# Where the roots of LayerNorm's statistics are computed: spread over attention's turns, and three groups of images in front of the recurrence

## What was changed

`finish_stats_alone` takes `parts`, so that its chain can be done in four pieces, and `beside`, called at each of its waits. The chain for tiles 20 to 31 goes from turn 10 into turns 5 to 8, one part in each. For m1 the first chain covers tiles 0 to 15, in parts in turns 26 to 29, and the second, in turn 37, tiles 16 to 27. m1 begins in turn 34. The images for the recurrence get three chains: tiles 0 to 11 in step 5, 12 to 23 in step 8 with the scalings of images 4 and 5 between its operations, and 24 to 31 in step 10 with ScalarE's square root and a reciprocal. GpSimd's copy of the bias moves from the start of the block to m0's fifth step.

```diff
@@ -139,32 +140,43 @@
     dve.wait_ge(sem, base + 7)
 
 
-def finish_stats_alone(dve, s, tiles, n, sem, base):
+def finish_stats_alone(dve, s, tiles, n, sem, base, parts=(0, 1, 2, 3), beside=None):
 
     mean_even, mean_odd = s.raw[:, tiles, 1], s.raw[:, tiles, 4]
     diff, var, quarter, root = (s.tmp[:, j, tiles] for j in range(4))
     whole = mybir.dt.int32
-    dve.tensor_tensor(diff, mean_even, mean_odd, ALU.subtract).then_inc(sem, 1)
-    dve.tensor_tensor(s.mean[:, tiles], mean_even, mean_odd, ALU.add).then_inc(sem, 1)
-    dve.tensor_tensor(var, s.raw[:, tiles, 2], s.raw[:, tiles, 5], ALU.add).then_inc(sem, 1)
-    dve.wait_ge(sem, base + 3)
-    dve.scalar_tensor_tensor(quarter, diff, 0.25, diff, ALU.mult, ALU.mult).then_inc(sem, 1)
-    dve.tensor_scalar(var, var, 1.0 / n, LN_EPS, ALU.mult, ALU.add).then_inc(sem, 1)
-    dve.tensor_scalar(s.mean[:, tiles], s.mean[:, tiles], 0.5, None, ALU.mult).then_inc(sem, 1)
-    dve.wait_ge(sem, base + 6)
-    dve.tensor_tensor(var, var, quarter, ALU.add).then_inc(sem, 1)
-    dve.wait_ge(sem, base + 7)
-    dve.tensor_scalar(root.bitcast(whole), var.bitcast(whole), 1, None, ALU.logical_shift_right).then_inc(sem, 1)
-    dve.wait_ge(sem, base + 8)
-    dve.tensor_scalar(root.bitcast(whole), root.bitcast(whole), -1.0, float(0x5f3759df), ALU.mult, ALU.add).then_inc(sem, 1)
+
+    def wait(count):
+        if beside is not None:
+            beside(dve)
+        dve.wait_ge(sem, base + count)
+
+    if 0 in parts:
+        dve.tensor_tensor(diff, mean_even, mean_odd, ALU.subtract).then_inc(sem, 1)
+        dve.tensor_tensor(s.mean[:, tiles], mean_even, mean_odd, ALU.add).then_inc(sem, 1)
+        dve.tensor_tensor(var, s.raw[:, tiles, 2], s.raw[:, tiles, 5], ALU.add).then_inc(sem, 1)
+        wait(3)
+        dve.scalar_tensor_tensor(quarter, diff, 0.25, diff, ALU.mult, ALU.mult).then_inc(sem, 1)
+        dve.tensor_scalar(var, var, 1.0 / n, LN_EPS, ALU.mult, ALU.add).then_inc(sem, 1)
+        dve.tensor_scalar(s.mean[:, tiles], s.mean[:, tiles], 0.5, None, ALU.mult).then_inc(sem, 1)
+        wait(6)
+        dve.tensor_tensor(var, var, quarter, ALU.add).then_inc(sem, 1)
+    if 1 in parts:
+        wait(7)
+        dve.tensor_scalar(root.bitcast(whole), var.bitcast(whole), 1, None, ALU.logical_shift_right).then_inc(sem, 1)
+        wait(8)
+        dve.tensor_scalar(root.bitcast(whole), root.bitcast(whole), -1.0, float(0x5f3759df), ALU.mult, ALU.add).then_inc(sem, 1)
     for turn in range(3):
-        dve.wait_ge(sem, base + 9 + 3 * turn)
-        dve.tensor_tensor(diff, root, root, ALU.mult).then_inc(sem, 1)
-        dve.wait_ge(sem, base + 10 + 3 * turn)
-        dve.scalar_tensor_tensor(quarter, diff, -0.5, var, ALU.mult, ALU.mult).then_inc(sem, 1)
-        dve.wait_ge(sem, base + 11 + 3 * turn)
-        dve.scalar_tensor_tensor(s.rstd[:, tiles] if turn == 2 else root, quarter, 1.5, root, ALU.add, ALU.mult).then_inc(sem, 1)
-    dve.wait_ge(sem, base + 18)
+        if turn + 1 in parts:
+            wait(9 + 3 * turn)
+            dve.tensor_tensor(diff, root, root, ALU.mult).then_inc(sem, 1)
+            wait(10 + 3 * turn)
+            dve.scalar_tensor_tensor(quarter, diff, -0.5, var, ALU.mult, ALU.mult).then_inc(sem, 1)
+            wait(11 + 3 * turn)
+            dve.scalar_tensor_tensor(s.rstd[:, tiles] if turn == 2 else root, quarter, 1.5, root, ALU.add, ALU.mult)\
+               .then_inc(sem, 1)
+    if 3 in parts:
+        dve.wait_ge(sem, base + 18)
 
 
 def build(nc, A):
@@ -712,22 +724,45 @@
         joined, joined_kept, gn_stats = sem("gn_joined"), sem("gn_joined_kept"), sem("gn_stats")
         N_BANK = (bank[4], bank[7])
         gn_rows = [work[:, i // 8, i % 8 * 2 * C:(i % 8 + 1) * 2 * C].rearrange("p (h c) -> p h c", c=C) for i in range(IMAGES)]
-        gn_finished = {6: (slice(0, 16), 0), 8: (slice(16, 24), 18), 9: (slice(24, 28), 36), 10: (slice(28, 32), 54)}
-        gn_scaled = {6: range(0, 4), 7: range(4, 8), 8: range(8, 12), 9: range(12, 14), 10: range(14, 16)}
-        gn_moved = {7: range(0, 4), 8: range(4, 8), 9: range(8, 12), 10: range(12, 16)}
-
-        def scale_images(dve, n):
-
-            if n in gn_finished:
-                tiles, base = gn_finished[n]
-                dve.wait_ge(m1["measured"], tiles.stop // 4)
-                finish_stats_alone(dve, stats, tiles, C, gn_stats, base)
-            for i in gn_scaled.get(n, ()):
+        gn_var, gn_dev = sem("gn_var"), sem("gn_dev")
+        gn_scaled = {6: range(0, 3), 7: range(3, 4), 9: range(6, 10), 10: range(10, 12)}
+        gn_moved = {6: range(0, 2), 7: range(2, 4), 8: range(4, 6), 9: range(6, 10), 10: range(10, 16)}
+        gn_last = slice(24, 32)
+
+        def scale_half(dve, i, h):
+
+            t = i * HALVES + h
+            return dve.tensor_scalar(gn_rows[i][:, h, :], x[:, t, :], stats.mean[:, t:t + 1],
+                                     stats.rstd[:, t:t + 1], ALU.subtract, ALU.mult)
+
+        def scale_images(dve, images):
+
+            for i in images:
                 for h in range(HALVES):
-                    t = i * HALVES + h
-                    op = dve.tensor_scalar(gn_rows[i][:, h, :], x[:, t, :], stats.mean[:, t:t + 1],
-                                           stats.rstd[:, t:t + 1], ALU.subtract, ALU.mult)
+                    op = scale_half(dve, i, h)
                 op.then_inc(normed_ready, 1)
+
+        def finish_images(dve, n):
+
+            if n == 5:
+                dve.wait_ge(m1["measured"], 3)
+                finish_stats_alone(dve, stats, slice(0, 12), C, gn_stats, 0)
+            if n == 8:
+                halves = iter([(i, h) for i in (4, 5) for h in range(HALVES)])
+
+                def one_half(dve):
+                    for i, h in itertools.islice(halves, 1):
+                        op = scale_half(dve, i, h)
+                        if h:
+                            op.then_inc(normed_ready, 1)
+
+                dve.wait_ge(m1["measured"], 6)
+                finish_stats_alone(dve, stats, slice(12, 24), C, gn_stats, 18, beside=one_half)
+            if n == 10:
+                dve.wait_ge(m1["measured"], quads)
+                finish_group_start(dve, stats, gn_last, C, 36, gn_stats, gn_var)
+                finish_group_end(dve, stats, gn_last, 36, gn_stats, gn_dev, 0)
+                scale_images(dve, range(12, 16))
 
         def turn_images(pe, n):
 
@@ -745,6 +780,9 @@
         def place_images(act, n):
 
             for i in gn_moved.get(n, ()):
+                if i == 12:
+                    act.wait_ge(gn_var, 1)
+                    act.activation(stats.tmp[:, 3, gn_last], stats.tmp[:, 1, gn_last], ACT.Sqrt).then_inc(gn_dev, 1)
                 act.wait_ge(image_turned, i // 2 * 2 + 2)
                 for h in range(HALVES):
                     first = i % 2 * TOK + h * P
@@ -755,20 +793,24 @@
                 op.then_inc(image_placed, 1)
 
         m1_stats, measured = sem("m1_stats"), sem("at_measured")
-        m1_finished = {34: (slice(0, 24), 0), 37: (slice(24, 28), 18), 40: (slice(28, 32), 36)}
+        m1_finished = {26 + part: (slice(0, 16), 0, (part,)) for part in range(4)}
+        m1_finished |= {37: (slice(16, 28), 18, (0, 1, 2, 3)), 40: (slice(28, 32), 36, (0, 1, 2, 3))}
         m0 = mlp_steps("m0", 0, x, N2_G, N2_B, bank[0:1], bank[5:8], bank[4:5])
         m0_in_front = {0: range(0, 9), 2: (9,), 3: (10,)}
         m0_sum, m0_var, m0_dev = sem("m0_sum"), sem("m0_var"), sem("m0_dev")
         at_first, at_rest = slice(0, 20), slice(20, 32)
 
-        def finish_tiles(dve, tiles, base):
-
-            dve.wait_ge(m0["measured"], tiles.stop // 4)
-            finish_stats_alone(dve, stats, tiles, C, s_sum, base)
-            dve.scalar_tensor_tensor(offset[:, tiles], stats.mean[:, tiles], -1.0, stats.rstd[:, tiles], ALU.mult, ALU.mult)               .then_inc(offset_ready, 1)
+        def finish_tiles(dve, tiles, base, parts=(0, 1, 2, 3)):
+
+            if 0 in parts:
+                dve.wait_ge(m0["measured"], tiles.stop // 4)
+            finish_stats_alone(dve, stats, tiles, C, s_sum, base, parts)
+            if 3 in parts:
+                dve.scalar_tensor_tensor(offset[:, tiles], stats.mean[:, tiles], -1.0, stats.rstd[:, tiles], ALU.mult, ALU.mult)\
+                   .then_inc(offset_ready, 1)
 
         values_blank = sem("at_blank")
-        m1_behind = {35: (0,), 36: (1,), 37: (2,), 39: (3,), 40: range(4, quads + 3)}
+        m1_behind = {34: (0,), 35: (1,), 36: (2,), 38: (3,), 39: (4,), 40: range(5, quads + 3)}
         with nc.Block() as block:
             @block.sync
             def _(sp):
@@ -778,13 +820,14 @@
 
             @block.gpsimd
             def _(pool):
-                pool.wait_ge(loaded["attn"], counts["attn"])
-                pool.tensor_copy(bias[:, :, :], bias_raw[:, :, :].rearrange("p m h -> p h m")).then_inc(prepared, 1)
 
                 def step(k, turn, live):
                     odd = turn % 2
```

(19 more changed lines are left out.)

## The program it belongs to

```python
def _layernorm(x, w, b):
    m = jnp.mean(x, axis=-1, keepdims=True)
    v = jnp.mean(jnp.square(x - m), axis=-1, keepdims=True)
    return (x - m) * jax.lax.rsqrt(v + LN_EPS) * w + b
...
# first layer's tail: MLP "m0"
m = jax.nn.gelu(h2 @ w1 + b1, approximate=False) @ w2 + b2
...
# second layer: attention per window, then MLP "m1"
attn = jnp.einsum('bhnd,bhmd->bhnm', q, k) * scale + bias
attn = jax.nn.softmax(attn, axis=-1)
out = jnp.einsum('bhnm,bhmd->bhnd', attn, v)
x = shortcut + (out @ proj_w + proj_b)
m = _layernorm(x, ln2_w, ln2_b)
x = x + jax.nn.gelu(m @ mlp_w1 + mlp_b1, approximate=False) @ mlp_w2 + mlp_b2
...
# third layer: the recurrence reads the normalised images
xn = _layernorm(x, ln_g, ln_b)
```

## Where the time went without the edit

| | before |
|---|---|
| median of 3 runs | 1062.33 us (1057.53 to 1062.93) |
| the profiled execution: its time, its span | 1060.9 us, 1058.9 us |
| granted TensorE clock, mean | 0.982 |
| TensorE busy | 967.3 us, 91% |
| VectorE busy | 579.7 us, 55% |
| ScalarE busy | 470.4 us, 44% |
| GpSimd busy | 289.7 us, 27% |

### Profiler output for the unedited kernel

One profiled execution on the slowest core, in us unless ns is written; L12 is line 12 of the kernel. 1 busy time (PEld: TensorE's weight loads), 2 busy tenths in 40 slices (PEclk: granted clock), 3 DMA queues, 4 the chain that ended last, 5 costly groups with the idle time before them and its releaser, 6 DMA issues. The chain is left out here.

```text
span 1058.9 us, 48906 instructions
## 1 busy us (share of the span) xinstructions
PE 967.3 (91%) x21430; PEld 709.5 (67%) x21430; DVE 579.7 (55%) x2280; ACT 470.4 (44%) x1448; POOL 289.7 (27%) x704
## 2 busy tenths in 40 slices
PE   4999989979999797899999999999999999887898
PEld 3999867757777575666666666666666666575566
DVE  5544573587777757445544554444555455575441
ACT  0212355567887546444444444344444444422153
POOL 1000021278888410111111111233333333310020
PEclk9999999999999898899999999999999999999999
DMA  6400000000000000000000000000000000032201
GB/s 228 125 1 1 1 24 1 2 2 2 3 2 3 2 1 1 17 22 27 21 27 22 22 27 21 27 21 22 27 22 27 16 5 4 4 103 41 41 16 45
DMA packets 21310, 27.14 MB, mean 26 GB/s; under 512 B 9807, under 2 KB 19273, under 8 KB 20969
## 3 DMA queue, kind: packets, MB, share of 16 engines
q1 hardware_dynamic: 17894, 20.85, 7.0%
q10 hardware_dynamic: 3204, 3.17, 1.2%
HBM read 20.66 MB, written 1.57 MB: 21 GB/s over the span
## 5 line engine op out<-in xcount | busy, mean ns | idle before, releaser
L1173 PE MATMUL bank<-gru_w,x_norm_t 128*16 128x96 f32 x4096 | 154.1, 247 | 0.0
L1283 ACT ACTIVATE scratch<-bank 128x96 f32<-128x96 f32 x256 | 64.3, 251 | 174.4 <-PE bank L1179 174.4
L1341 DVE TENSOR_TENSOR scratch<-scratch,bank 128x96 f32<-128x96 f32 x256 | 65.1, 254 | 139.9 <-ACT scratch L1283 139.9
L1179 PE MATMUL bank<-gru_w,scratch 128*16 128x96 f32 x4096 | 135.3, 249 | 0.7
L1179 PE MATMUL bank<-gru_w,work 128*16 128x96 f32 x4096 | 135.2, 249 | 0.0
L1179 PEld LDWEIGHTS bank<-gru_w,scratch 128*16 128x16 f32 x4096 | 74.2, 95 | 61.3 <-DVE scratch L1348 58.8
L1348 DVE TENSOR_TENSOR scratch<-bank,work 96x64 f32<-96x64 f32 x256 | 56.5, 221 | 103.3 <-PE bank L1225 103.3
L1219 PE MATMUL bank<-pick,scratch 128*32 128x64 f32 x1536 | 80.1, 231 | 27.7 <-DVE scratch L1341 17.9
L1219 PEld LDWEIGHTS bank<-pick,scratch 128*32 128x32 f32 x1536 | 38.7, 108 | 93.4 <-DVE scratch L1341 93.3
L1173 PEld LDWEIGHTS bank<-gru_w,x_norm_t 128*16 128x16 f32 x4096 | 95.5, 97 | 0.1
L1179 PEld LDWEIGHTS bank<-gru_w,work 128*16 128x16 f32 x4096 | 76.6, 96 | 25.2
(11 more groups left out here) (183 smaller groups left out, 1895.0 us busy)
## 6 DMA issues: line engine op xcount, KB each, us to landing
dead_early<-in_mix_full SPq DMA_DIRECT2D x36, 144.0 KB
arena<-in_x_nat ACTq DMA_DIRECT2D x4, 384.0 KB, 5.7
x<-in_x_win SPq DMA_DIRECT2D x1, 1536.0 KB
out_x<-x SPq DMA_DIRECT2D x8, 192.0 KB, 1.9
scratch<-in_mix_full SPq DMA_DIRECT2D x10, 144.0 KB
x_norm_t<-in_mix_full SPq DMA_DIRECT2D x10, 144.0 KB
work<-in_mix_full SPq DMA_DIRECT2D x8, 144.0 KB
dead_early<-in_gru_wih SPq DMA_DIRECT2D x2, 432.0 KB, 5.2
```

The costliest lines, as they stand in the source:

```text
L1173: pe.matmul(out[32 * c:32 * c + IMAGES, :], x_norm_t[:, s if c < 2 else TOK - 1 - s, :], gru_wx[:, c, gate * C:(gate + 1) * C], start=True ...
L1179: op = pe.matmul(out[32 * c:32 * c + IMAGES, :], state[:, c, :], gru_wh[:, c, gate * C:(gate + 1) * C], start=start, stop=stop, skip_group ...
L1283: act.activation(reset, R_PS, ACT.Sigmoid).then_inc(factors_ready, 1)
L1341: dve.tensor_tensor(gated, reset, N_PS, ALU.mult).then_inc(gated_ready, 1)
```

## On the chip

About level: a run takes 0.47% more time than it did.

The changed kernel took 1068.02 us, median of 20 runs (1062.40 to 1071.54), beside 1064.91 us for the kernel before in 20 runs (1057.53 to 1068.30). The ratio is 1.0047, 95% interval 1.0027 to 1.0067: about 5.0 us slower, between 2.9 and 7.1. The two medians themselves lie 3.1 us apart.

What follows compares the result with a forecast made beforehand. The prediction took a loop through GpSimd, TensorE and VectorE to bound attention's turns, and TensorE the MLP. Its terms, 9.8 + 2.2 - 6.5 - 1.5 - 1.1 = +2.9 us on 1062.3, gave 1065 us, range 1051 to 1073.

Steps and rivals of the forecast that it cites:

- The waits: In turns 5 to 8 and 26 to 29, each part waits through three GpSimd operations, holding VectorE about 3.7 us.
- The size in turns 26 to 29: Four parts of the chain at these turns' ends, nearly 2.8 us each less what the loop gets back: +9.8 us.
- Turns 5 to 8: Four parts where GpSimd is less full: +7.5 us, less 5.3 saved from the chain in turn 10, so +2.2.
- The start of m1: Behind attention's last turns: the chain over 24 tiles goes, with TensorE's idle 4.98 us; MLP begins a turn earlier: -6.5 us.
- The images: At the end, the shorter root and one group fewer take perhaps 1.5 us of the waits before the last images.
- The bias copy: It no longer runs beside the first statistics, where one operation took 1.33 us for 0.22: -1.1 us.
- What bounds a turn: In attention's turns, a loop through GpSimd, TensorE and VectorE was said to bound the kernel; no size given.
- The strongest way to the other side: Parts slip through GpSimd's gaps into VectorE's idle 0.91 us; both chains cost about a microsecond each, time 1050 us.

## Afterwards

### Why the prediction was right, and where it was not

The change made the kernel slower by 0.47% (0.27 to 0.67%), 1068.0 us by the median; forecast were 1065 us and slower, by the mechanism that the runs bear out. The main cause is that VectorE's small operations on statistics in SBUF, float or integer, wait until the GpSimd operation that is running has ended, and that the change cut two chains of such operations into eight pieces, each put beside GpSimd's operations. In turns 26 to 29 alone this took 11.4 us: 29.44 instead of 18.06. With GpSimd's operations cut short there, turns 26 to 34 took 35.5 us, as before the change, instead of 47.4.

That the time came so near is in part luck. The steps of the forecast sum to +2.9 us, the same steps read from the traces to +8.9 us (without 1.7 us by which a low clock lengthened m0 in the one trace of the kernel before), and the runs show +5.0; why they show 3.9 us less than the traces is open. The outcome of 0.47% lies in the class "within 0.5%", which had a chance of 0.32, and its interval reaches into "slower by over 0.5%", which had 0.36.

- **The waits.** Forecast: every part waits through all three GpSimd operations of its turn and holds VectorE about 3.7 us. In turns 26 to 29 that is what happened: three operations of 0.17 us took 1.26 or 1.27, 1.40 or 1.46, and 0.95 or 0.96 us, each ending with a GpSimd operation, and the turns lasted 7.13 to 7.55 us instead of 4.51. With GpSimd's three operations cut to 0.22 us each, at the same places, all of the parts' operations took 0.16 to 0.19 us. With the same parts moved to where GpSimd has run dry, in front of the reciprocal that it waits for, the four turns lasted 4.51 to 4.88 us and the kernel took 1050.97 us, 1.6% less than with the change.
- **The size in turns 26 to 29.** Forecast +9.8 us: four parts of nearly 2.8 us, 11.2 together, so less 1.4 that the loop gives back. Measured from turn 26 to turn 34: +11.9. Each of the four turns grew by 2.6 to 3.0 us, 11.4 together, as forecast. Turn 30 did give back 1.0 us (3.52 us instead of 4.51), but turn 31 took it away again: it lasted 6.01 us, at a granted clock of 0.54, with TensorE busy all the time. A low clock behind turns in which TensorE has to wait was no term of the forecast. In one piece the same chain cost four turns of 22.9 us instead of 29.4, and the kernel took 1061.65 us.
- **Turns 5 to 8.** Forecast +7.5 less 5.3 saved, +2.2; measured +8.0 (turns 3 to 8: 30.6 us instead of 22.7) less 4.5 (turns 9 to 11: 14.3 instead of 18.8), +3.5. Here two of the four parts met only one or two long waits (1.33 us; 1.33 and 1.40 us), their first operations slipping in ahead of GpSimd's, so the gross cost was about as forecast; the one piece of the kernel before had cost a little less than the forecast took for it.
- **The start of m1.** Forecast -6.5 us for the chain that is gone, with TensorE's idle 4.98 us, and the earlier start. With the images done as before, turn 34 to the recurrence took 75.13 us instead of 81.75: -6.6. The size is right, but idle time alone did not make it. On the same matmuls up to m1's fourth sum TensorE was busy 41.4 us before and 37.9 in that run, 3.4 less: behind its idle time in the kernel before, the granted clock was 0.50 from 351.7 to 361.9 us. The forecast did not name the clock, so that the size came out is in part luck.
- **The images, the step that missed most.** Forecast: the shorter root and one group fewer take 1.5 us off the waits before the last images. In the traces the new images cost 1.4 us (turn 34 to the recurrence 76.53 us, and 75.13 with the images as before), a miss of 2.9; in the runs the two kernels, at 1.0047 and 1.0043 of the time before, cannot be told apart. The last wait did shrink (4.25 to 3.00 us) and one of 1.84 us went, but the scalings laid between the operations of the chain in step 8 made TensorE wait 2.53 us and ScalarE 5.37 us for images 4 and 5. Right behind that wait the granted clock was 0.51 for 3.4 us, and six up-projections took 4.15 us instead of 2.74. The forecast looked at the end alone.
- **The bias copy.** Forecast -1.1; measured -1.2: the operation that took 1.33 us takes 0.17.
- **What bounds a turn.** The forecast named a loop through GpSimd, TensorE and VectorE. That was wrong: with GpSimd's work cut from 4.0 to 0.7 us per turn, and with the parts in place, turns still lasted 4.51 to 4.57 us. The nearest bound in the traces is TensorE itself: in the kernel before it was busy for 54.64 of the 57.00 us from 246 to 303 us, with no wait that the profile lists, and at a granted clock of 0.54 a turn took 6.01 us, all of it busy. No run isolated this. It would also explain why the parts in front of the reciprocal cost 0 to 0.37 us a turn instead of 0.65 to 1.1: VectorE and GpSimd have slack there.
- **The strongest way to the other side** was parts that slip by GpSimd, at 1050 us. In the places that the change chose they mostly did not, but moved by some lines inside the same turns they nearly did, at 1051 us.

The Trainium skill, SBUF — State Buffer, section "Who interferes with whom", says that VectorE shares a second pair of ports with GpSimd, that an operation with two inputs in SBUF, or a `tensor_scalar` in its two-port mode, needs it, that it is taken for a whole instruction, and that the second to come blocks fully. This case's traces agree: 1.26, 1.40 and 0.96 us to the ends of GpSimd's operations, while the addition of the bias with one input in PSUM (0.69 us), the statistics (0.26 us) and the reductions (0.95 us) take as long beside GpSimd's full operations as beside the ones cut short, and GpSimd's operations stay at 1.47 us, 1.52 at most. By the same section "Issue order, not op shape, decides who blocks"; here GpSimd's operations stand back to back, 1.43 or 1.44 us from start to start, so that VectorE, which issues a dependent operation 0.2 us after the one before, comes second in each wait of turns 26 to 29.

### What to carry to other kernels

Before you spread a chain of small dependent VectorE operations over a pipeline's turns, look at what GpSimd does at the place of each piece: beside operations that follow one another without a gap, each piece can cost GpSimd's whole run (here 3.7 us for 0.6 us of work), while one piece pays it once. The gap to use is the one in which GpSimd waits for VectorE: just ahead of the operation that releases it, the same pieces were nearly free (0 to 0.37 us a turn). A slot that is idle on one engine is not free as long as a second engine holds what the operation needs. And read the granted clock behind every wait of TensorE that a change adds or removes: here it made 1.5 us of the loss in one turn and, in the traces, the whole loss of the images.

### What the runs showed of the hardware that was not expected

- Integer operations wait as well: the shift and the negate-and-add on int32 took 1.26 and 1.40 us beside GpSimd's operations, 0.17 us without them.
- Just as an operation that waited ends, one more can slip in: behind a `tensor_tensor` of 1.27 us, ended by GpSimd's first operation, a second, independent one started with GpSimd's next operation and took 0.17 us, and that GpSimd operation took 1.52 us instead of 1.47. The third, 0.09 us later, waited 1.46 us.
- The granted clock was at its lower level behind both groups of parts in the changed kernel: 0.50 from 210.1 to 216.9 us, where TensorE had been busy for 3.32 of the 7.49 us of turn 5, and 0.51 from 336.3 to 343.2 us, where it had been busy for 4.60 of the 7.23 us of turn 29. With the parts in front of the reciprocal it was 1.00 from 21 to 392 us.
- Cutting GpSimd's work in a turn from 4.0 to 0.7 us left the turn at 4.51 us.
